# Last group of a fused graph network: candidate sums and z gate by batch pairs, with the first pair's rows, supports and statistics placed among the second pair's gates

### What does this kernel compute?

```python
def _L0_gnn_ref(...):
    x_conv = ...   # two convolutions over the nodes, 1 and 17 taps
    x_nmp = jnp.einsum('bnm,bmd->bnd', A, msg)
    x_in = jnp.concatenate([x_conv, x_nmp], axis=-1)
    gi = x_in @ w_ih.T + b_ih
    gh = x @ w_hh.T + b_hh
    r = jax.nn.sigmoid(gi_r + gh_r)
    z = jax.nn.sigmoid(gi_z + gh_z)
    nn_ = jnp.tanh(gi_n + r * gh_n)
    return (1.0 - z) * nn_ + z * x

def _L1_gnn_ref(x, adj, weight, bias):
    support = jnp.einsum('bni,io->bno', x, weight)
    return jnp.einsum('bnm,bmo->bno', adj, support) + bias

x = _layernorm(x + _L0_gnn_ref(x, ...))
x = _layernorm(x + _L1_gnn_ref(x, adj, weight, bias))
```

### Which lines change?

All of it is in the last group's half k = 1. The candidate's input sums are made by pairs of batches too, in two banks (`last_in`), so the sum, the tanh, the differences and the blend go by pairs on VectorE and ScalarE. TensorE's order becomes: candidate sums of pair 0, z of pair 0, candidate sums of pair 1; then, ahead of pair 1's z gate, the transposes of half 0, the eight supports of half 0's high part, and the two transposes of pair 0's half 1 (`last_gates`). VectorE takes the statistics of batches 0 and 1 ahead of the last blend. On ScalarE both calls of `results_beside` (rows of the previous group's result) come ahead of a z tanh each, and `u_high(g, 0)` comes ahead of the first candidate. What is computed is the same.

```diff
--- before.py
+++ after.py
@@ -643,6 +643,10 @@
                 return [(slice(0, COLS), bank_z(g, k)[:])]
             half = COLS // 2
             return [(slice(h * half, (h + 1) * half), bank_[:, 0:half]) for h, bank_ in enumerate((gate_banks[2], gate_banks[1]))]
+
+        def last_in_bank(part):
+
+            return (gate_banks[0], work[2])[part][:, 0:COLS // 2]
 
         def adj_parts(g):
 
@@ -1085,6 +1089,12 @@
                         wait(act, S["nx"], KT * g)
                     act.activation(n[:, k, :], r[:, k, :], ACT.Tanh, bias=bg[:, 2, k:k + 1]).then_inc(S["n_done"], 1)
 
+                def last_candidate(part):
+
+                    cut, _ = z_parts(g, 1)[part]
+                    act.wait_ge(S["n_in"], KT * (g + 1) + part)
+                    act.activation(n[:, 1, cut], r[:, 1, cut], ACT.Tanh, bias=bg[:, 2, 1:2]).then_inc(S["n_done"], 1)
+
                 def u_high(m, k, *parts):
 
                     for part, (cut, _) in enumerate(z_parts(m, k)):
@@ -1202,27 +1212,27 @@
                     deviations(0, "moments", "var", range(2, GB))
                     last_rows()
                     support_high(range(2, GB))
-                    results_beside(g - 2, range(2, GB))
                 if last and not behind:
                     last_results()
                 if ahead:
                     conv_nodes(g + 1, 1)
                 if now:
                     hidden_half(1)
-                    if not ahead:
-                        last_adj_high()
+                if ahead:
                     candidate(1)
-                if ahead:
                     conv_high(g + 1)
                     neighbours_high(g + 1)
-                if now:
                     u_high(g, 0)
-                if ahead:
                     z_tanh(1)
                 elif now:
+                    last_adj_high()
+                    u_high(g, 0)
+                    last_candidate(0)
+                    results_beside(g - 1, range(0, 2))
                     z_tanh(1, 0)
-                    results_beside(g - 1, range(0, 2))
                     u_high(g, 1, 0)
+                    last_candidate(1)
+                    results_beside(g - 1, range(2, GB))
                     z_tanh(1, 1)
                     act.activation(unread[:], eps[:, 0:1], ACT.Sqrt)
 
@@ -1417,17 +1427,44 @@
                         wait(dve, S["u_low"], KT * g)
                     dve.tensor_tensor(u[:, k, :], x[i][:, k, :], n[:, k, :], ALU.subtract).then_inc(S["diff"], 1)
                     dve.tensor_tensor(n[:, k, :], x[i][:, k, :], n[:, k, :], ALU.add).then_inc(S["nx"], 1)
-                    for part, (cut, _) in enumerate(z_parts(g, k)):
-                        if part == 1:
-
-                            u_low(g, 0)
-                        done = KT * g + k + 1 + part
-                        dve.wait_ge(S["z_tanh"], done)
-                        dve.wait_ge(S["diff"], KT * g + k + 1)
-                        dve.scalar_tensor_tensor(u[:, k, cut], z[:, k, cut], 1.0, u[:, k, cut], ALU.add, ALU.mult).then_inc(S["zdiff"], 1)
-                        dve.wait_ge(S["zdiff"], done)
-                        dve.wait_ge(S["nx"], KT * g + k + 1)
-                        dve.scalar_tensor_tensor(u[:, k, cut], u[:, k, cut], 0.5, n[:, k, cut], ALU.mult, ALU.add).then_inc(S["u_done"], 1)
+                    done = KT * g + k + 1
+                    dve.wait_ge(S["z_tanh"], done)
+                    dve.wait_ge(S["diff"], done)
+                    dve.scalar_tensor_tensor(u[:, k, :], z[:, k, :], 1.0, u[:, k, :], ALU.add, ALU.mult).then_inc(S["zdiff"], 1)
+                    dve.wait_ge(S["zdiff"], done)
+                    dve.wait_ge(S["nx"], done)
+                    dve.scalar_tensor_tensor(u[:, k, :], u[:, k, :], 0.5, n[:, k, :], ALU.mult, ALU.add).then_inc(S["u_done"], 1)
+
+                def last_reset():
+
+                    dve.wait_ge(S["r_tanh"], KT * (g + 1))
+                    dve.wait_ge(S["hn_half"], KT * (g + 1))
+                    dve.scalar_tensor_tensor(r[:, 1, :], r[:, 1, :], 1.0, hn[:], ALU.add, ALU.mult).then_inc(S["rn"], 1)
+
+                def last_sum(part):
+
+                    cut, _ = z_parts(g, 1)[part]
+                    dve.wait_ge(S["rn"], KT * (g + 1))
+                    dve.wait_ge(S["pe_in"], KT * (g + 1) + part)
+                    dve.tensor_tensor(r[:, 1, cut], last_in_bank(part), r[:, 1, cut], ALU.add).then_inc(S["n_in"], 1)
+
+                def last_differences(part):
+
+                    cut, _ = z_parts(g, 1)[part]
+                    dve.wait_ge(S["n_done"], KT * (g + 1) + part)
+                    dve.tensor_tensor(u[:, 1, cut], x[i][:, 1, cut], n[:, 1, cut], ALU.subtract).then_inc(S["diff"], 1)
+                    dve.tensor_tensor(n[:, 1, cut], x[i][:, 1, cut], n[:, 1, cut], ALU.add).then_inc(S["nx"], 1)
+
+                def last_blend(part):
+
+                    cut, _ = z_parts(g, 1)[part]
+                    done = KT * (g + 1) + part
+                    dve.wait_ge(S["z_tanh"], done)
+                    dve.wait_ge(S["diff"], done)
+                    dve.scalar_tensor_tensor(u[:, 1, cut], z[:, 1, cut], 1.0, u[:, 1, cut], ALU.add, ALU.mult).then_inc(S["zdiff"], 1)
+                    dve.wait_ge(S["zdiff"], done)
+                    dve.wait_ge(S["nx"], done)
+                    dve.scalar_tensor_tensor(u[:, 1, cut], u[:, 1, cut], 0.5, n[:, 1, cut], ALU.mult, ALU.add).then_inc(S["u_done"], 1)
 
                 def norm_stats(which, source, stats_sem, moments_sem, group, batches=range(GB)):
                     for b in batches:
@@ -1527,7 +1564,6 @@
                                               moments[:, 0, b, 0:1], rstd[:, 0, b:b + 1], ALU.subtract, ALU.mult).then_inc(S["x2"], 1)
                     else:
 
-                        node_moments(range(0, 2))
                         node_moments(range(2, 3))
                         inverse(0, "var", "rstd", 0)
                         dve.wait_ge(S["rstd"], g)
@@ -1567,20 +1603,29 @@
                     for h in range(2):
                         graph_rows(g - 1, h)
                     graph_moments(g - 1)
-                if now:
+                if ahead:
                     reset_and_sum(1)
                 if now and not ahead:
+                    last_reset()
+                    last_sum(0)
                     dve.wait_ge(S["yrstd"], g)
                     dve.scalar_tensor_tensor(shift[:, 2, :], moments[:, 1, :, 0], -1.0, rstd[:, 1, :], ALU.mult, ALU.mult).then_inc(S["yshift_beside"], 1)
                 if ahead:
                     conv_sums(g + 1)
                     neighbours_low(g + 1)
-                if now:
-                    if g < GROUPS - 1:
-                        u_low(g, 0)
-                    if ahead:
-                        conv_low(g + 1)
+                if ahead:
+                    u_low(g, 0)
+                    conv_low(g + 1)
                     blend(1)
+                elif now:
+                    last_differences(0)
+                    last_blend(0)
+                    last_sum(1)
+                    u_low(g, 0)
+                    last_differences(1)
+                    dve.wait_ge(S["pe_uT"], GROUPS)
+                    norm_stats(0, lambda b: row_banks(False)[0][:, b * D:(b + 1) * D], "stats", "moments", g, range(0, 2))
+                    last_blend(1)
 
             steps(step)
 
@@ -1796,14 +1841,60 @@
                         pe.wait_ge(S["hn_half"], KT * g + 2)
                     begun = (g, k) == (0, 0)
                     terms = [] if begun else x_terms(i, KT + k) + neighbour_terms(i, KT + k)
-                    for cut, sums in z_parts(g, k):
-                        cut_terms = [(w, [p[:, cut] for p in r_]) for w, r_ in terms + conv_terms(i, KT + k)]
-                        products(sums, cut_terms, first=not begun).then_inc(S["pe_z"], 1)
-
-                def turn_rows(k, b):
+                    products(bank_z(g, k)[:], terms + conv_terms(i, KT + k), first=not begun).then_inc(S["pe_z"], 1)
+
+                def turn_rows(k, b, banks):
 
                     at = (b % 2) * D + k * P
-                    return nc.tensor.transpose(row_banks(now)[b // 2][:, at:at + P], u[:, k, b * P:(b + 1) * P], ident[:])
+                    return nc.tensor.transpose(banks[b // 2][:, at:at + P], u[:, k, b * P:(b + 1) * P], ident[:])
+
+                def last_in(part):
+
+                    cut, _ = z_parts(g, 1)[part]
+                    terms = [(w, [p[:, cut] for p in r_]) for w, r_ in neighbour_terms(i, 2 * KT + 1) + conv_terms(i, 2 * KT + 1)]
+                    if part == 0:
+                        pe.wait_ge(S["z_tanh"], KT * g + 1)
+                    else:
+                        pe.wait_ge(S["e"], GROUPS)
+                    products(last_in_bank(part), terms).then_inc(S["pe_in"], 1)
+
+                def last_z(part):
+
+                    cut, sums = z_parts(g, 1)[part]
```

(92 more changed lines are left out.)

### What does the profiler show before the change?

How to read it: one execution, slowest core, us unless ns; L and a number is a source line. 1 busy time by engine, 2 the same in 40 slices (tenths; PEclk the granted TensorE clock), 3 DMA queues, 4 the chain that set the end, 5 groups by cost and what they waited for, 6 DMA issues and landing times.

```text
span 271.1 us, 4239 instructions; the slowest of 8 cores (268.8 to 271.1 us)
## 1 busy us (share of the span) xinstructions
PE 260.8 (96%) x1512; PEld 227.7 (84%) x1512; DVE 200.9 (74%) x438; ACT 150.1 (55%) x269; POOL 85.3 (31%) x94
## 2 busy tenths in 40 slices
PE   8979999999999999989999999999999999999992
PEld 7869999998888788867888888888888888888981
DVE  2888777755358675954965888787989959999884
ACT  1567888874447645536747434647253754233693
POOL 3046666604667453010000054100094100290410
PEclk9999999999999999999999999999999999999997
DMA  5784555004887353365410051120410300004013
GB/s 139 217 192 126 148 148 147 2 0 126 244 248 233 112 154 121 101 172 156 118 39 0 0 155 33 50 76 2 107 47 2 105 11 1 2 1 116 2 39 116
DMA packets 18713, 25.84 MB, mean 95 GB/s; under 512 B 2052, under 2 KB 11908, under 8 KB 18692
## 3 DMA queue, kind: packets, MB, share of 16 engines
q1 hardware_dynamic: 17984, 25.36, 33.1%
q10 hardware_dynamic: 708, 0.20, 0.3%
HBM read 19.27 MB, written 6.29 MB: 94 GB/s over the span
## 4 chain that ended last, share of the span: by engine, by line
PE 81%; DMA 8%; DVE 5%; ACT 2%; issue 1%; SPq 1%; ACTq 0%
PE gl_gate L1593 33%; PE gl_work L1593 14%; PE gl_gate L1615 8%; PE gl_work L496 5%; PE gl_work L510 4%; PE gl_work L1615 3%; PE gl_gate L496 3%; DMA x<-xT 3%; PE gl_gate L476 2%; DMA gl_spectra_in<-products_f 2%; DMA tr_taps<-taps 2%; PE gl_work L1689 1%; PE gl_work L476 1%; PE gl_work L1702 1%; PE gl_work L1806 1%
## 5 line engine op out<-in xcount | busy, mean ns | idle before, releaser
L934 POOL TENSOR_TENSOR gl_rstd<-gl_moments,gl_eps 128x4 f32<-128x4 f32 x3 | 1.7, 555 | 82.8 <-DVE gl_moments L1439 82.8
L765 POOL TENSOR_TENSOR hf_low<-spectra,hf_high 128x512 fp32r<-128x512 f32 x14 | 19.3, 1382 | 24.0 <-ACT hf_high L955 23.9
L321 POOL TENSOR_TENSOR tr_taps_low<-tr_taps,tr_taps_high 128x512 fp32r<-128x512 f32 (+1 forms) x11 | 17.1, 1550 | 11.6 <-DVE tr_taps_high L431 11.6
L1593 PE MATMUL gl_gate<-x_high,w_hh_high 128*128 128x512 f32 (+1 forms) x46 | 17.9, 389 | 0.0
L384 DVE TENSOR_TENSOR taps_spectrum_low<-gl_work,taps_spectrum_high 128x448 fp32r<-128x448 f32 x24 | 14.8, 622 | 4.0 <-ACT taps_spectrum_high L343 3.7
L1593 PE MATMUL gl_gate<-gl_nmp_high,w_ih_high 128*128 128x512 f32 (+1 forms) x46 | 17.8, 386 | 0.0
L955 ACT ACTIVATE hf_high<-spectra 128x512 fp32r<-128x512 f32 x14 | 8.8, 630 | 16.0 <-PE gl_gate L1615 15.8
L1593 PE MATMUL gl_gate<-x_low,w_hh_high 128*128 128x512 f32 (+1 forms) x46 | 17.6, 382 | 0.0
L1593 PE MATMUL gl_gate<-x_high,w_hh_low 128*128 128x512 f32 (+1 forms) x46 | 17.5, 381 | 0.0
L343 ACT ACTIVATE taps_spectrum_high<-gl_work 128x448 fp32r<-128x448 f32 x24 | 14.1, 586 | 6.2 <-PE gl_work L496 5.3
L1593 PE MATMUL gl_gate<-gl_nmp_high,w_ih_low 128*128 128x512 f32 (+1 forms) x46 | 17.5, 380 | 0.0
(11 more groups left out here) (346 smaller groups left out, 887.3 us busy)
## 6 DMA issues: line engine op xcount, KB each, us to landing
products_f<-yf_out SPq DMA_DIRECT2D x16, 256.0 KB, 3.5
gl_spectra_in<-products_f SPq DMA_DIRECT2D x6, 512.0 KB, 4.2
tr_taps<-taps SPq DMA_DIRECT2D x7, 384.0 KB, 5.3
tr_taps<-taps SPq DMA_DIRECT2D x8, 256.0 KB, 3.9
tr_x<-xT SPq DMA_DIRECT2D x8, 256.0 KB, 4.9
x<-xT SPq DMA_DIRECT2D x4, 512.0 KB, 5.7
w_ih_raw<-w_ihT SPq DMA_DIRECT2D x4, 384.0 KB, 5.2
adj<-adjT SPq DMA_DIRECT2D x4, 256.0 KB, 5.1
```

The source lines that it names most:

```text
L321: pool.tensor_tensor(taps_low_in[q % 2][:, cut], taps_in[q % 2][:, cut], taps_high_in[:, cut].bitcast(F32), ALU.subtract).then_inc(s_il, 1)
L765: engine.tensor_tensor(hf[f % 2][1], spectra[:, :, 2 * f:2 * f + 2, :], hf[f % 2][0].bitcast(F32), ALU.subtract).then_inc(done, 1)
L1593: mm = nc.tensor.matmul(out_, l, r_, start=first and j == 0, stop=last and j == len(calls) - 1)
```

### How long did it take before?

| what | value |
|---|---|
| time, median of 3 runs | 272.88 us (272.43 to 273.03) |
| profiled execution, its own time | 272.94 us |
| its span on the slowest core (0) | 271.1 us (8 cores: 268.8 to 271.1) |
| PE busy | 260.8 us, 96% |
| DVE busy | 200.9 us, 74% |
| ACT busy | 150.1 us, 55% |
| POOL busy | 85.3 us, 31% |
| share of PE in the chain that ended last | 81% |

### Faster or slower?

Run time went up by 0.88%.

The changed kernel takes 275.38 us (median of 4 runs, 275.11 to 275.93) beside 272.77 us of the kernel before on the same chip: slower, ratio 1.0088 with a 95% interval of 1.007 to 1.0107. Its profiled execution took 275.61 us, with a span of 273.8 us on the slowest core (271.0 to 273.8 us over the eight).

The account below looks back on a forecast made before the run. TensorE was taken to set the time until the first scaled supports: +0.14 us cut sums, +1.66 us moved operations, +0.6 us wait make 2.4 us, less at most 0.1 us: +2.3 us, 275.1 us, range 274.2 to 275.7 us.

Parts of the forecast that it names:

- TensorE sets the time there: Last gates, transposes, first supports: TensorE runs gapless until 260.55 us; 14 operations ahead of second z gate add 1.66 us.
- the cut of the sums: Candidate sums on TensorE: 12 wide matmuls become 24 narrow ones, adding 0.14 us.
- A wait of TensorE for the first z tanh: Third and fourth transposes need the first z tanh's bank; tanh ends at 256.2 us, TensorE arrives at 255.6 us: +0.6 us.
- The shift held by the GpSimd operation it overlaps: VectorE's shift, needed by two result rows, ends with the overlapping POOL operation at 254.64 us, also after the change.
- The early statistics give back 0.1 us at most: Behind the second z tanh, table load (1.28 us) and old ScalarE and VectorE orders limit the gain to 0.1 us.
- The sum: Whole kernel: second z gate ends 2.4 us later, at most 0.1 us returns; +2.3 us, 275.1 us.
- The way to a faster kernel: Early shift spares TensorE's wait; second pair's supports, 14 matmuls fewer after its gate, outweigh the delay: about 272.2 us, chance 0.05.

### Why was the prediction right?

**The main cause.** The change made the kernel 2.6 us slower because the second pair's z gate, which everything behind it waits for, ends later, and the work done in the meantime shortens almost nothing behind it. The last stage (from the start of ScalarE's last reading of the hidden sums to the issue of the last store) is 20.11 us long, not 17.77 us, and the second pair's z tanh starts 9.58 us after it began, not 7.03 us. Putting orders back one after another splits the 2.55 us of that delay:

| part of the delay of the second z tanh | us | from |
|---|---|---|
| six transposes and eight supports ahead of the z gate | 1.60 | 8.79 - 7.19 |
| wait for the first z tanh | 0.79 | 9.58 - 8.79 |
| candidate sums in two halves | 0.16 | 7.19 - 7.03 |

Here 8.79 us was measured with the first z tanh put ahead of the result rows, and 7.19 us with the orders of TensorE, VectorE's statistics and ScalarE's rows put back. The 1.60 us are put down to TensorE's operations because in the first of these two kernels the chain of waits runs through exactly those 14, 1.61 us long, without a gap. The shares hold for this order of putting back; in another order they come out otherwise, as told at the end of this section.

**TensorE sets the time there: right.** Before the change it was busy from 243.5 to 260.6 us without a gap, and moving 14 of its operations ahead of the z gate moved the gate by their time. The prediction said 14 x 0.12 = 1.66 us; 1.60 us was measured. For the cut of the sums it said 0.14 us, and 0.16 us was measured. The first supports take 0.95 us for eight in both kernels, whichever side of the gate they stand on, and TensorE had no idle time to put them in.

**A wait of TensorE for the first z tanh: right in kind, undersized.** The prediction expected the shift at the same place, then 1.08 us of rows and 0.47 us of tanh, and TensorE idle for 0.6 us. The shift did end 4.24 us after the stage's start in both kernels (254.64 - 250.40 and 255.13 - 250.89), though the sum ahead of it was ready earlier. With the first z tanh put ahead of the rows the second z tanh came 0.79 us sooner, and the first support matmul began 5.19 us after the stage's start, not 5.97 us. Of these 0.78 us, 0.57 us show in the trace as idle time of TensorE ended by the first z tanh; the rest it does not separate, as the ends of matmuls in it are modelled.

**The shift held by the GpSimd operation it overlaps: right.** The prediction took the four-element shift to end with that operation. With GpSimd's low part of the adjacency started behind the shift, the shift took 0.16 us instead of 1.25 us, and the last stage fell from 20.11 to 19.30 us, as far as it fell with the tanh put first (19.30 us). The page "SBUF — State Buffer" of the Trainium skill, section "Who interferes with whom", says that a VectorE instruction with two SBUF inputs contends with a GpSimd instruction that reads SBUF, through a shared pair of ports that works as an exclusive lock, and that the order of issue decides which of the two is blocked. By that rule the shift, 0.06 us behind GpSimd's start, has to wait for its end; the trace agrees, with ends at 255.11 and 255.13 us.

**The early statistics give back 0.1 us at most: too low by 0.1 us, and only part of the reason.** The first scaled supports came 2.78 us behind the second z tanh, not 3.12 us, and the second ones then lost 0.14 us of the 0.34 us, so 0.2 us came back. The table load of 1.28 us does stand between the last tanh and every reader of the statistics, as the prediction said; with the readers moved as early as ScalarE's and VectorE's orders let them, the stage was 20.1 us, the same as without. But before the change the first scaled supports did not wait for the statistics: ScalarE stood idle for 0.44 us ahead of them until TensorE's support matmuls were done, and the change moved 14 operations out of their way. With TensorE's order and the statistics put back, and the z tanh so late by ScalarE's order that TensorE was through in time, they came 3.01 us behind the tanh, after VectorE's reciprocal. By that run about 0.1 us of the 0.34 us are TensorE's shorter work behind the gate, a term that the prediction left out, and about 0.2 us the earlier statistics.

**The sum: right.** The prediction added 2.4 us of delay, took 0.1 us off, and said +2.3 us and 275.1 us (272.88 + 2.3 is 275.18); the stage grew by 2.34 us. So close a match is partly luck, for two misses cancelled: the wait was 0.2 us longer and 0.1 us more came back. The remaining 0.27 us of the 2.61 us between the medians lie outside that stage; no more than the runs of one kernel differ by, and without a known cause.

**The way to a faster kernel: it did not come.** It asked for a shift early enough that TensorE never waits, and for later work shortened by more than the gate's delay. With the shift early (GpSimd's operation behind it) the kernel still took 274.33 us, and with the first z tanh ahead of the rows 274.42 us; in both the scaled supports followed the second z tanh 2.77 us behind, no sooner than in the changed kernel, so the later work gave back 0.2 us against a gate delay of 1.76 us.

**What the prediction did not see.** A second bound lies beneath the first. With TensorE's order put back and ScalarE's new order kept, the second z tanh still started at 8.41 us of the stage, because the second candidate and two result rows of 1.08 us ran up to it without a gap, and the kernel took 274.25 us. So TensorE's order is worth 1.60 us of the tanh's delay once ScalarE's is put back, but only 1.17 us while it stands. And the second pair's transposes had moved behind ten supports, the first pair's behind eight. In the changed kernel no cost of the former shows, since TensorE stood idle there for 0.29 us until the second pair's blend was done, but with all other orders put back the placing of both cost 0.6 us (a last stage of 18.62 us against 18.00 us).

### What carries over to other kernels?

On an engine that has no gap, work moved ahead of the operation that the end waits for delays that operation by its full duration (here 1.60 us for 14 operations). What comes back is bounded by whatever the readers of that work wait for besides (here a table load, and 0.2 us came back), so follow their chain before moving it. Look also at rows that are merely stored: put ahead of the z tanhs on ScalarE they cost 0.8 us through TensorE's wait, and with TensorE's order put back they still held the second tanh (8.41 us against 7.19 us). When several engines' orders change together, put them back one after another: each can hide a part of the next one's cost, as ScalarE's order hid behind TensorE's here.

### What did the hardware show?

A VectorE operation of four elements per partition took 1.25 us because it started 0.06 us behind a GpSimd operation of 1.29 us, and 0.16 us when it started ahead of it. With the GpSimd operation held back, the hold fell on the next VectorE operation that met it, 1.52 us against 0.41 us, so here the order chose which operation paid, and did not remove the cost. The last stage agrees within 0.05 us on the eight cores of one execution, while the cores' spans differ by more than 2 us, so differences of 0.2 us in it could be read where the times of whole runs leave them near their noise. One execution of each kernel was profiled; how far that stage differs between executions of one kernel was not measured.
